# Finding the second half's expert slots before the first expert tile, and leaving one addition per batch to the denominators' product

## What was changed

The route of part "b" is found in one piece before the first expert tile; of it, only the counting of the later tiles' experts stays between the tiles, at tiles 1 and 3 and no longer at 6 and 7. GpSimd sends part "b" right behind part "a", and all output tiles after that. In each batch the very last exponential tile is no longer added by GpSimd: TensorE's product with ones takes it as a second operand, accumulated in the same bank.

```diff
 # tensor, vector and scalar engine: ahead of the expert tiles
+            dve_scale_late(dve, "b", AHEAD, NT, 1)
+            dve_back(dve, BATCH - 1)
+            dve.wait_ge(sem("logits_back"), BATCH)
+            dve_one_hot_late(dve, "b", AHEAD, NT)
+            dve_weight_late(dve, "b", AHEAD, NT)
+            dve_starts_late(dve, "b", *run_b, small[:, 6, :])
+            dve_slots_late(dve, "b", AHEAD, NT)
             dve_experts(dve, "f2")
...
+            act_exp_top_late(act, "b", AHEAD, NT)
             act_experts(act, "f2")
...
+            pe_back(pe, BATCH - 1, PAIRS * (BATCH - 1) + 1)
+            pe_ranks_late(pe, "b", NT - AHEAD)
             pe_experts(pe, "f2")
 # the same calls taken out of the expert tiles
-                if t == 0:
-                    dve_scale_late(dve, "b", AHEAD, NT, 1)
-                elif t == 1:
-                    dve_back(dve, BATCH - 1)
-                    dve.wait_ge(sem("logits_back"), BATCH)
-                    dve_one_hot_late(dve, "b", AHEAD, NT)
+                if t == 1:
+                    dve_counts_late(dve, small[:, 5, :], small[:, 6, :])
                 elif t == 3:
-                    dve_weight_late(dve, "b", AHEAD, NT)
-                elif t == 4:
-                    dve_starts_late(dve, "b", *run_b, small[:, 6, :])
-                elif t == 5:
-                    dve_slots_late(dve, "b", AHEAD, NT)
-                elif t == 6:
-                    dve_counts_late(dve, small[:, 5, :], small[:, 6, :])
-                elif t == 7:
                     dve_codes_late(dve)
 # GpSimd
             for t in range(AHEAD):
                 pool_scatter(pool, "a", t)
-            for t in range(FIRST_OUT):
-                pool_row_out(pool, t)
             pool.wait_ge(sem("scale_late"), 4)
             pool.wait_ge(sem("slots_late"), 2)
             for t in range(AHEAD, NT):
                 pool_scatter(pool, "b", t)
-            for t in range(FIRST_OUT, SLOT_TILES_2):
+            for t in range(SLOT_TILES_2):
                 pool_row_out(pool, t)
 # attention: the last tile's sum
-                            nc.gpsimd.tensor_tensor(t, t, prob(k, kt).rearrange("p a n -> p (a n)"), ALU.add) \
-                                .then_inc(sem("summed"), 1)
+                            if k < 2 * PAIRS - 1 or kt < KT - 1:
+                                nc.gpsimd.tensor_tensor(t, t, prob(k, kt).rearrange("p a n -> p (a n)"), ALU.add) \
+                                    .then_inc(sem("summed"), 1)
...
-                        last = nc.tensor.matmul(ps_x[h, :], ones[:, 0:HD], prob_sum[:, c, a, :], start=True, stop=True)
+                        last = nc.tensor.matmul(ps_x[h, :], ones[:, 0:HD], prob_sum[:, c, a, :], start=True,
+                                                stop=not last_half)
+                    if last_half:
+
+                        for a, h in enumerate(head_rows):
+                            last = nc.tensor.matmul(ps_x[h, :], ones[:, 0:HD], prob(2 * p + c, KT - 1)[:, a, :],
+                                                    start=False, stop=True)
```

More of the change, by code:

```diff
@@ L79 @@
 LOADING = 8
-FIRST_OUT = 4
 EARLY_GROUPS = 5
@@ L879, in tile @@
                     turn_hidden(t - 1, (k - 1) % RING_2)
[L880 to L883, removed]
             pe.wait_ge(sem(f"experts_loaded_{tag}"), 32)
@@ L944, in tile @@
                         copy_hidden(t - 1, (k - 1) % RING_2)
-                    if t == 2:
-                        act_exp_top_late(act, "b", AHEAD, NT)
             if tag == "f2":
@@ L1237, in build @@
         STEP_B = PAIRS * STEPS
-        SUM_B = PAIRS * 2 * (KT - 1)
+        SUM_B = PAIRS * 2 * (KT - 1) - 1
         NORM_B = PAIRS * 2 - 1 + QUARTERS
@@ L1328, in denominators @@
                 def denominators(p, c):
-                    pe.wait_ge(sem("summed"), SUM_B * b + (2 * p + c + 1) * (KT - 1))
+                    last_half = p == PAIRS - 1 and c == 1
+                    pe.wait_ge(sem("summed"), SUM_B * b + (2 * p + c + 1) * (KT - 1) - last_half)
                     for a, h in enumerate(head_rows):
-                        last = nc.tensor.matmul(ps_x[h, :], ones[:, 0:HD], prob_sum[:, c, a, :], start=True, stop=True)
+                        last = nc.tensor.matmul(ps_x[h, :], ones[:, 0:HD], prob_sum[:, c, a, :], start=True,
[4 more added lines that the diff above has]
+                                                    start=False, stop=True)
                     last.then_inc(sem("denoms"), 1)
```

## The program it belongs to

```python
x = x + 0.5 * _L0_ffn_ref(_layernorm(x), gate_w, w_gate, w_up, w_down)
x = x + _L0_attn_ref(_layernorm(x), Wq, Wkv_down, Wk_up, Wv_up, Wo)
x = x + 0.5 * _L0_ffn_ref(_layernorm(x), gate_w, w_gate, w_up, w_down)
# _L0_ffn_ref: each token goes to the one expert with its largest logit
logits = x @ gate_w.T
sel = argmax(logits);  rw = sigmoid(max(logits))
xs = x * (rw * (sel == e))[:, None]
out += (xs @ w_up[e].T) * silu(xs @ w_gate[e].T) @ w_down[e].T
# _L0_attn_ref
attn = softmax(q @ k.T * 64 ** -0.5);  out = (attn @ v) @ Wo.T
```

## Where the time went without the edit

| | |
|---|---|
| median of 3 runs | 1086.6 us (1086.14 to 1090.54) |
| the profiled execution | 1091.98 us, span 1090.1 us |
| TensorE matmul busy | 964.7 us, 88% |
| VectorE busy | 703.9 us, 65% |
| GpSimd busy | 696.2 us, 64% |
| ScalarE busy | 475.5 us, 44% |
| mean granted TensorE clock | 0.942 of full speed |

### Its profile

The page is one execution under the profiler, slowest core; times in us unless marked ns, Lnnn a source line. Parts: engine busy times, 40 slices in busy tenths (PEclk is TensorE's granted clock), DMA queues, the critical chain, the costliest instruction groups (busy, mean ns, idle before and its releaser), DMA issues.

```text
span 1090.1 us, 14484 instructions
## 1 busy us (share of the span) xinstructions
PE 964.7 (88%) x5008; PEld 517.9 (48%) x5008; DVE 703.9 (65%) x1139; ACT 475.5 (44%) x766; POOL 696.2 (64%) x396
## 2 busy tenths in 40 slices
PE   6199966989999999999998999999899999876994
PEld 4178732433444454443445444444554444355783
DVE  4845468457688665667776477767656777755662
ACT  4724431534444344444541544444234445525562
POOL 0065340687899917776871677777467788881775
PEclk9589856898999999999999999999999999998997
DMA  9445411043111010000001000000100030014351
GB/s 323 155 128 162 122 55 68 6 141 109 15 15 16 25 49 1 0 2 1 1 1 68 1 1 1 1 2 1 67 2 1 1 116 2 1 68 137 135 148 51
DMA packets 39733, 59.92 MB, mean 55 GB/s; under 512 B 5866, under 2 KB 33518, under 8 KB 38640
## 3 DMA queue, kind: packets, MB, share of 16 engines
q1 hardware_dynamic: 17664, 25.14, 6.9%
q0 software_dynamic: 8736, 17.91, 6.1%
q10 hardware_dynamic: 13264, 15.97, 4.3%
HBM read 27.50 MB, written 25.85 MB: 49 GB/s over the span
## 4 chain that ended last, share of the span: by engine, by line
PE 64%; DVE 15%; POOL 9%; ACT 4%; issue 3%; DMA 2%; ACTq 1%; POOLq 0%; SPq 0%
PE ps_o L1311 16%; PE ps L1298 11%; PE ps L1128 8%; DVE maxes L1134 7%; PE ps L844 6%; POOL arena_b L1779 6%; PE ps_x L1108 5%; DVE rows_store L1678 4%; PE ps L1453 3%; PE ps_x L1332 2%; POOL sorted_x L1019 2%; PE ps L828 2%; ACT rows_store L762 1%; PE ps_x L860 1%; PE ps_o L860 1%
## 5 line engine op out<-in xcount | busy, mean ns | idle before, releaser
L1134 DVE TENSOR_REDUCE maxes<-ps 128x2 f32<-128x1024 f32 x256 | 310.7, 1217 | 196.0 <-PE ps L1128 195.3
L1779 POOL TENSOR_TENSOR arena_b<-arena_b 128x1024 f32<-128x1024 f32 x112 | 272.3, 2437 | 176.4 <-PE ps_o L1311 140.8
L1779 POOL TENSOR_TENSOR arena_b<-arena_b,hot_store 128x1024 f32<-128x1024 f32 x112 | 272.5, 2433 | 68.5 <-PE ps_o L1311 35.3
L1298 PE MATMUL ps<-q_split,keys_now 64*128 64x512 f32 x1536 | 205.0, 392 | 0.0
L1537 ACT ACTIVATE arena_b<-ps 128x1024 f32<-128x1024 f32 x144 | 143.2, 1023 | 101.2 <-PE ps L1298 101.2
L1298 PEld LDWEIGHTS ps<-q_split,keys_now 64*128 64x128 f32 x1536 | 145.4, 186 | 32.7 <-issue 4.1
L1311 PE MATMUL ps_o<-arena_b,latent_now 128*64 128x512 f32 x576 | 148.2, 616 | 1.3 <-ACT arena_b L1537 1.3
L1537 ACT ACTIVATE hot_store<-ps 128x1024 f32<-128x1024 f32 x112 | 111.9, 1022 | 57.5 <-PE ps L1298 57.5
L1311 PE MATMUL ps_o<-hot_store,latent_now 128*64 128x512 f32 x448 | 116.5, 616 | 2.5 <-ACT hot_store L1537 2.5
L1678 DVE RECIPROCAL rows_store<-rows_store 128x256 f32<-128x256 f32 (+1 forms) x72 | 112.6, 1565 | 4.8 <-ACT rows_store L1548 4.8
L1128 PE MATMUL ps<-keys_max_now,q_split 64*128 64x512 f32 x384 | 93.9, 485 | 7.6 <-DVE maxes L1134 6.4
(11 more groups left out here) (323 smaller groups left out, 1140.3 us busy)
## 6 DMA issues: line engine op xcount, KB each, us to landing
sorted_y<-arena_b ACTq DMA_DIRECT2D x40, 128.0 KB, 2.0
x_res<-sorted_x SPq DMA_DIRECT2D x32, 130.0 KB, 3.0
x_res<-x_in SPq DMA_DIRECT2D x4, 1024.0 KB, 13.6
scaled_x<-rows_store SPq DMA_DIRECT2D x16, 256.0 KB, 2.1
keys_now<-keys_next SPq DMA_DIRECT2D x4, 1024.0 KB, 4.6
sorted_x<-blank ACTq DMA_DIRECT2D x2, 1560.0 KB, 13.0
sorted_x<-blank ACTq DMA_DIRECT2D x2, 1430.0 KB, 10.2
arena_a<-w_gu SPq DMA_DIRECT2D x1, 2048.0 KB, 14.4
```

The lines of the kernel that those rows point to most:

```text
L1134: nc.vector.tensor_reduce(maxes[:, 2 * m:2 * m + 2], bank[:, :, :], AX_X, ALU.max) \
L1298: last = nc.tensor.matmul(ps_s[n % 2][:, a, :], keys_now[h, key, k], query[h, p, q], start=False, stop=(kt >= KT - STRIDE and query is q_h ...
L1779: nc.gpsimd.tensor_tensor(t, t, prob(k, kt).rearrange("p a n -> p (a n)"), ALU.add) \
```

## On the chip

The edit saved 1.4% of the run time.

The changed kernel took 1072.5 us (median of 4 runs, 1070.61 to 1074.65) against 1087.3 us of the kernel before (4 runs, 1086.14 to 1090.54): a ratio of 0.986, with a 95% interval of 0.9831 to 0.9888. The profiled execution took 1074.65 us, its span is 1072.8 us, and the mean granted TensorE clock is 0.952, against 0.942 before.

A forecast was written before the change was run, and what follows sets the result against it. GpSimd's unbroken row of scatters and output sends was taken to set the second mixture's end. From 1086.6 us, 12.5 us gained there and 1.5 us lost in attention gave about 1076 us, range 1071 to 1082.

The forecast's parts named there:

- GpSimd's row of sends: Second mixture: 16 scatters and 42 output tiles without a pause set the end; last send from 1082.7 to about 1070 us.
- What starts the row: Second mixture: part b's slots, ready only at 1005.3 us, start GpSimd's sends; with the change ready near 988 us.
- The chain's length: Finding part b's slots before the expert tiles: nine microseconds alone, first tile about 0.5 to 1 us later.
- The forecast's way to be slower: Part b's chain takes some 20 us alone, delaying early tiles and sends: about 1092 us; chance of slower 0.04.
- Who ends last now: End of the second mixture: expert tiles end last near 1069 us, nearly level with GpSimd near 1068 us.
- The step that failed: Denominators in attention: extra product costs 1.08 us per batch, last batch gains about 0.6 us; 1.5 us lost in all.
- the attention term: Denominators' extra product over attention's four batches: 1.5 us lost in all.
- the term of the route: Second mixture: part b's slots found before the expert tiles move the last send earlier, 12.5 us gained.

## Looking back

### Why the prediction was right, and where a step of it failed

**The main cause: GpSimd's row of sends starts earlier.** The forecast said that GpSimd's scatters and output sends set the end of the second mixture, that what starts them is part b's slots, and that finding the slots ahead of the expert tiles moves the last send by 12.5 us. The route change alone, with attention as before, took 1073.9 us against 1088.0 us, about 13 us of a total gain of about 15 us. In the traces the last send stands 12.3 us closer to the standard deviations of part b, which end attention, and 13.2 with the last batch's 0.9 us, against the 12.5 forecast.

**What starts the row was read too simply.** In the kernel before the slots were ready at 1005.32 us, and GpSimd's last wait ahead of part b's scatters was for the fourth output tile (1.28 us, until 1007.33). So the slots alone did not hold the row; the four outputs ahead of it did as well, and the change moved both. With the early slots but four outputs sent ahead of part b the kernel took 1080.0 us; with the new order but the slots still found between the tiles, and attention as before, 1092.0 us, no gain; with both 1072 us.

**The chain's length.** Estimated at nine microseconds alone and a first tile 0.5 to 1 us later: it takes 9.3 us, and VectorE's first expert copy comes 9.3 us after part b's standard deviations, where it was 8.2 us before. The forecast's way to be slower, a chain of 20 us by two switches of ScalarE's tables and trips to TensorE, did not come: VectorE waited 0.77 us for TensorE's ranks, and the table for the exponential was loaded (974.11 to 975.39) while VectorE worked.

**Who ends last now.** The forecast had the tiles end last, nearly level with GpSimd. With eight of 46 outputs left out the kernel took 1073.1 us and gained nothing, and GpSimd then waited for each tile: the tiles set the pace near the end. In the changed kernel's trace the last tile is done at 1062.14 us and its send begins at 1064.41, because the last tiles come faster than GpSimd sends them. So both are nearly level, as forecast, but with GpSimd 2 to 3 us behind: from part b's standard deviations to the last tile it takes 88.0 us and not 96.2, so the tiles gained 8 us where the forecast had 5.

**The step that failed: the attention part was counted as a loss of 1.5 us.** In this part the last exponential tile of each batch is no longer added by GpSimd; TensorE's product with ones takes it as a second operand. By the median it is a gain. This product alone, without the route, made the kernel about 4 us faster (1083.5 us, ratio 0.9962, interval 0.9942 to 0.9982). The cost was sized about right: the second product holds the next projections up by 0.86 us (1.87 us from the first product to the next projection, 1.01 us before). What was missed is what GpSimd's addition did to VectorE. At the ends of batches 1 and 2 both engines wanted to work at the same time, and VectorE's normalization, on which TensorE's projections wait, took 2.86 us beside GpSimd's addition and 0.68 us without it. The forecast looked for TensorE's wait on the sum, the only wait that names GpSimd, and not at the duration of the instruction next to it. With a GpSimd addition put back on memory that no other engine reads, 5.2 us were lost and the normalization took 2.42 us. The product shortens only the long executions: the shortest runs of the kernel before (1082.24 to 1083.68 us on that chip) are as short as those with the product (1082.65 to 1085.03).

The Trainium skill, in its page "SBUF — State Buffer", section "Who interferes with whom", says that a VectorE instruction with two inputs in SBUF contends with a GpSimd instruction that reads SBUF, and that the order of issue decides which of them stands still. The traces agree: in the kernel with the route changed alone both orders were seen, at two ends of batches of one execution, VectorE 0.68 us with GpSimd's two additions at 5.41 us, and VectorE 2.87 us with the additions at 4.84 us.

**The second half of that loss is TensorE's clock, and it is not settled.** After its wait of 3.19 us the 16 projections took 5.38 us at a granted clock of 0.80 over the stretch in the profiled execution of the kernel before, and 3.69 us at 1.00 in the changed one. But with the route changed alone TensorE waited the same 3.19 us once and came back at 1.00, 3.69 us. At the end of batch 0, where TensorE's waits hardly differ (1.87 and 1.83 us), the clock fell to 0.79 before and not after; of the 13 profiled executions of all kernels it fell there in three. That fall cost the projections 0.91 us, and the second product 0.86, which is why batch 0 gave nothing in the traces. So a long wait went with a fall in some executions and not in others, and no run here shows what decides.

**The spread of the kernel before** (1080.7 to 1095.1 us over three chips) goes with which of the two engines comes first. A profiled execution with the same attention and GpSimd's outputs in the new order took 1084.45 us, the shortest of its ten runs, and had VectorE first at both ends of batches. The profiled one of the kernel before took 1091.98 us and had GpSimd first at both. With the addition held back until the normalization is done, and the route as before, 12 runs lay within 1081.2 to 1085.2 us. What decides which comes first is not shown. The profiled execution of the kernel before, one of the long ones, shows 6 us at three ends of batches, where the runs give 3 to 5.

**The sum.** 13 us of the route and 4 of the product are a little more than the measured 15; their intervals cover the difference. The forecast of 1076 us is 3.5 us above the time, and the attention term, which has the wrong sign, is off by some 5 us; the term of the route, 12.5 us, lies within 1 us of what the traces show.

**A faster version.** Making GpSimd wait is enough in the first three batches: with GpSimd's last addition held back until the normalization is done, and the product on TensorE in the last batch alone, the kernel took 1069.2 and 1069.9 us on two chips, and on the first of these the changed kernel took 1071.9 us.

### What to carry to other kernels

An engine that waits for nobody can still hold another up: where the same instruction takes 0.68 us in one place and 2.86 us in another, look at what runs beside it, not only at the releasers. To take such work out of the way of a critical instruction, putting it behind that instruction (1069.2 us) can be worth more than moving it to another engine (1071.9 us). A kernel whose times fall into groups may hold such a race: look at both orders before judging a median. And when one engine's unbroken row of sends sets the end, what counts is when its first unavoidable wait ends: bring that input forward and put nothing that waits ahead of it; early slots behind waiting sends gave half of the gain at most (1080.0 us), and the new order without the early slots none (1092.0 us).

### What the runs showed of the hardware

That a 128x1024 addition on GpSimd and a 128x512 product of two SBUF operands on VectorE take turns whole was not foreseen in the forecast: 2.86 us are 2.18 more than it takes alone, and in the other order GpSimd's two additions grew by 0.57 us. That the whole addition is waited for shows in the ends: VectorE's instruction ended 0.54 to 0.55 us after GpSimd's addition, whether that addition took 1.89 us (on spare memory) or 2.4 us. The indirect sends of GpSimd did not show such a slowing: nearly all 0.96 to 1.00 us each with 0.30 us between them, beside a VectorE at work on the tiles. And TensorE's projections after a wait of 2.75 to 3.19 us ran partly at the lower clock at four ends of batches (5.10 to 5.38 us for 16) and wholly at the higher at one (3.69 us).
